# An alpha-and-norm product of its own, an earlier grid reciprocal, and chosen pivots on TensorE in an eigensolver-and-GNN kernel

## The chip, the cores and the metric

The kernel runs on 8 cores of one Trainium2 chip. Each core runs the same program on its 16 of the 128 batch entries and repeats the work on the 128x128 adjacency matrix by itself. The metric is the device time in microseconds of the slowest core, the median of the runs.

## The reference, cut to what matters

```python
def L0(features, A, W1, b1, W2, b2):
    deg = sum(A, 0) + sum(A, 1) - diagonal(A)
    d = where(deg > 0, rsqrt(deg), 0)
    L_norm = d[:, None] * (diag(deg) - A) * d[None, :]
    _, U = eigh(L_norm)                       # 128 x 128
    agg = einsum('mn,bnd->bmd', U.T, features)
    return einsum('nm,bmd->bnd', U, relu(agg @ W1 + b1) @ W2 + b2)

h = relu(layernorm(x));  x = x + L0(h, adj, ...)
h = relu(layernorm(x));  x = x + L1(h, adj, ...)   # two graph layers, four short LSTMs
```

`x` is 128 x 128 x 128 in float32 (batch, node, feature). The change touches only the eigendecomposition of `L_norm`.

## The kernel before, in words

There is no compiler's schedule and no planner: each engine has its own program, an instruction list in the order of the Python text, and the engines meet at counting semaphores (`wait_ge`, `then_inc`). All engines keep their order, so an instruction that waits holds up all that is queued behind it on its engine.

The stages on each core are: loading and constants; the normalised Laplacian (to about 11 us); a Householder reduction of it to tridiagonal form, one step for each `k` from 0 to `STEPS` - 1 = 125 (to about 298 us); a coarse search for the eigenvalues on a grid, counting negative pivots; two finer counting passes (`LOCAL_PASSES`), each 64 rows from both ends towards the middle, with `SHIFTS` = 10 shifts for each eigenvalue; eigenvectors from a twisted factorisation; three refinements; then the dense layers and the LSTMs. Row `i` of a tile belongs to partition `i`, and in the search each partition looks for its own eigenvalue.

One step `k` (with `w` = `k` + 1) of the Householder loop does the following.

- TensorE: the row product of `x_col` with the identity (`bank[0]`, columns `w` to `N`, where column `w` gives alpha and column `N` the squared norm); warm products of constants that keep the clock up (`keep_warm`); after `a_ready`, `A x` as a column (`bank[2]`) and as a row (`bank[1]`); warm products; after `v_ready`, the product of `V`'s column with `A` (`bank[3]`, `av_psum`); warm products; now and then a piece of set-up work.
- ScalarE: the root of the norm (`sigma`), the copy of the whole row from PSUM (`row_copied`), `inv_below`, `y_scaled` (behind `col_psum`), `pab`, `x_row_tau` (the row times `tau`) and `p_betas`, then set-up work.
- VectorE, in this order: reciprocal of `sigma` (L1298), `beta`, `den`, alpha + beta (L1304), `tau` (L1306), `q_col`, the product over the row that gives `m_col` (L1312), the next `x_col`, `k_col`, `B`, `tu`, `grid_step`, the update of `A` (columns `w` + 1 to `N`), statistics and set-up. The short ones written through `stt` have line L1134.
- GpSimd, in this order: `V[:, k]` behind `beta_ready` (L458), `ab` behind `a_ready` (L460), `tx` behind `tau_ready` (L463), then `grid_row(k - 5)` in two instructions (L445 and L447), which uses the reciprocal of the step before, then pieces of diagonals and masks.

`grid_step(k)` (L1228) is VectorE's half of the grid: for `k` from `GRID_LAG` = 5 it waits for `grid_pivot` from GpSimd's L447 of the same step and takes the reciprocal of 16 columns; every eighth step it also counts. The update of `A` stands directly behind it:

```python
dve.wait_ge(tu_parts, 2 * (k + 1))
stt(tu, tx, k_col, pab, ALU.mult, ALU.subtract).then_inc(update_parts, 1)
grid_step(k)
dve.wait_ge(update_parts, 3 * (k + 1))
stt(A[:, w + 1:N], x_row_tau[:, w + 1:N], tu, B[:, w + 1:N], ALU.mult, ALU.subtract).then_inc(a_ready, 1)
```

After the second counting pass each partition has chosen one of its ten shifts (`chosen`, one-hot). GpSimd clamps all `pivots` (128 x 1280), multiplies them by `chosen` and adds the ten parts up in 18 instructions (L516, L517, L522), to give the inner pivots `q_fwd` and `q_bwd`; meanwhile VectorE computes `d_less_lam` (L1449) and runs the outer half of the twisted factorisation, 64 turns of four 128x1 instructions (L1454, L1456 and two of L1134), and waits for `pivots_chosen` only behind it. ScalarE's `early_signs_of(1)` (L652) counts signs of the second pass's early rows, and GpSimd's `early_counted` (L513) hands that to VectorE.

## Time and profile before

| | |
|---|---|
| median of 3 runs | 567.07 us (561.6 to 574.81) |
| the profiled execution | 562.96 us |
| its span on the slowest core (core 0) | 561.1 us |
| spans of the other cores | 554.9 to 557.8 us |
| TensorE busy on core 0 | 450.4 us |
| VectorE busy | 471.3 us |
| ScalarE busy | 333.4 us |
| GpSimd busy | 229.9 us |
| mean granted clock of TensorE on core 0 | 0.904 of full speed |

All rows are of core 0. Times in rows are microseconds from the start of the span. PE is TensorE, PEld its weight load, DVE VectorE, ACT ScalarE, POOL GpSimd. L12 is line 12 of the kernel. "<-" in brackets at the end of a timeline row names what the engine sat idle for. Durations of neighbours on one engine overlap, so the distance from start to start is what an instruction costs its queue.

### The profile page before, as it was taken

To read this page: it belongs to the slowest core of one execution; us is meant where nothing else is said; L and a number is where in the kernel's file an instruction comes from. 1 tells how busy PE (TensorE), PEld (TensorE's weight loads), DVE (VectorE), ACT (ScalarE), POOL (GpSimd) and SP (SyncE) were. 2 spreads that over 40 slices of the span, in tenths; PEclk is the share of its full clock that TensorE was granted. 3 is DMA by queue.
4 is the path that set the end of the run, shared out by engine and by line. 5 is a ranking of instruction groups with operands and counts; after the bars stand their busy time and mean duration, and the time that the engine had idled before them with its cause. 6 is when DMAs were issued, how large, how long until landed. Compare 5 with 4: busy or idle time off the path is not lost.

```text
span 561.1 us, 11058 instructions; the slowest of 8 cores (554.9 to 561.1 us)
## 1 busy us (share of the span) xinstructions
PE 450.4 (80%) x2571; PEld 278.4 (50%) x2571; DVE 471.3 (84%) x2884; ACT 333.4 (59%) x1357; POOL 229.9 (41%) x847
## 2 busy tenths in 40 slices
PE   8998988999999999999994730770038999999996
PEld 4555555766666555555552620260014656445564
DVE  5999999799988888888888999997997583876665
ACT  3887766578887777777772417753001246876653
POOL 4477766566677777767776100004304000000000
PEclk9999999699999999999997775755559999999999
DMA  5300000000000000000000000000000000000002
GB/s 162 90 1 2 2 1 3 0 2 2 1 2 2 1 2 2 1 3 2 2 1 2 1 0 1 2 1 1 1 1 0 2 1 0 1 0 2 0 1 75
DMA packets 6105, 5.24 MB, mean 9 GB/s; under 512 B 244, under 2 KB 5016, under 8 KB 6040
## 3 DMA queue, kind: packets, MB, share of 16 engines
q1 hardware_dynamic: 6040, 4.54, 2.9%
q8 instruction: 20, 0.33, 0.3%
q14 instruction: 45, 0.37, 0.2%
HBM read 3.49 MB, written 1.05 MB: 8 GB/s over the span
## 4 chain that ended last, share of the span: by engine, by line
DVE 40%; PE 27%; POOL 19%; issue 8%; ACT 4%; POOLq 0%; DVEq 0%; ACTq 0%
PE bank L808 27%; DVE work L1134 13%; POOL work L458 6%; POOL grid_next_part L445 5%; DVE grid_recip L1228 5%; DVE step_cols L1134 5%; POOL late_cols L463 4%; POOL grid_pivots L447 3%; DVE work L1298 2%; DVE work L1398 1%; DVE work L1400 1%; DVE work L1456 1%; DVE work L1312 1%; ACT normal_turned L696 1%; ACT sign_scratch L652 1%
## 5 line engine op out<-in xcount | busy, mean ns | idle before, releaser
L808 PE MATMUL bank<-ones,warm_weights 128*128 128x512 f16 (+2 forms) x734 | 214.7, 368 | 39.6 <-DVE work L1134 38.5
L808 PE MATMUL bank<-work 128*128 128x1 f32 (+46 forms) x672 | 126.8, 285 | 15.2 <-DVE work L1134 8.0
L808 PEld LDWEIGHTS bank<-work 128*128 128x128 f32 x672 | 98.1, 194 | 72.4 <-DVE work L1134 48.8
L808 PEld LDWEIGHTS bank<-ones,warm_weights 128*128 128x128 f16 x734 | 84.0, 129 | 55.8 <-issue 45.0
L1134 DVE SCALAR_TENSOR_TENSOR work<-work 128x10 f32<-128x10 f32 (+6 forms) x421 | 90.1, 252 | 11.0 <-ACT work L786 10.5
L622 ACT ACTIVATE step_cols<-bank,ident_tiny,step_cols 128x1 f32<-128x1 f32 x126 | 44.3, 351 | 12.5 <-PE bank L808 0.7
L619 ACT ACTIVATE step_cols<-below,work 128x1 f32<-128x1 f32 x126 | 37.1, 294 | 23.6 <-DVE work L1298 20.1
L808 PE MATMUL bank<-H,split_weights 128*128 128x256 f16 (+2 forms) x198 | 47.6, 396 | 0.0
L777 ACT ACTIVATE work<-bank,bias_cols,sign_tmp 128x256 f32<-128x256 f32 (+2 forms) x66 | 37.0, 630 | 14.3 <-PE bank L808 14.0
L445 POOL TENSOR_SCALAR grid_next_part<-grid_recip,work 128x16 f32<-128x16 f32 x120 | 42.8, 356 | 0.1
L458 POOL TENSOR_SCALAR work<-ident,work 128x1 f32<-128x1 f32 x63 | 23.2, 368 | 47.5 <-DVE work L1134 47.3
L626 ACT ACTIVATE normal_turned<-work 128x126 f32<-128x126 f32 (+62 forms) x126 | 42.4, 337 | 0.0
L1228 DVE RECIPROCAL grid_recip<-grid_pivots 128x16 f32<-128x16 f32 x121 | 30.6, 253 | 12.6 <-POOL grid_pivots L447 8.1
L613 ACT ACTIVATE step_cols<-bank 128x1 f32<-128x1 f32 x126 | 21.5, 170 | 29.2 <-PE bank L808 28.8
L624 ACT ACTIVATE step_cols<-bank,late_cols 128x1 f32<-128x1 f32 x126 | 32.9, 261 | 9.5 <-POOL late_cols L460 1.0
L458 POOL TENSOR_SCALAR work<-ident,work,ident_x_odd 128x1 f32<-128x1 f32 x63 | 23.2, 368 | 35.5 <-DVE work L1134 35.4
L808 PEld LDWEIGHTS bank<-ident_x_odd,work 128*128 128x128 f32 x126 | 19.1, 191 | 33.4 <-DVE work L1134 33.1
L463 POOL TENSOR_SCALAR late_cols<-work 128x1 f32<-128x1 f32 x126 | 34.7, 276 | 0.4 <-issue 0.4
L460 POOL TENSOR_SCALAR late_cols<-work 128x1 f32<-128x1 f32 x126 | 34.9, 277 | 0.0
L1134 DVE SCALAR_TENSOR_TENSOR work<-bank,late_cols,work 128x126 f32<-128x126 f32 (+62 forms) x126 | 34.3, 272 | 0.0
L628 ACT ACTIVATE p_betas<-bank,work 128x1 f32<-128x1 f32 x126 | 31.9, 253 | 0.8 <-DVE work L1134 0.2
L808 PEld LDWEIGHTS bank<-H,split_weights 128*128 128x128 f16 x198 | 20.6, 105 | 23.0 <-issue 1.0
(359 smaller groups left out, 1008.8 us busy)
## 6 DMA issues: line engine op xcount, KB each, us to landing
X<-in_x_dram SPq DMA_DIRECT2D x2, 512.0 KB, 8.5
out_dram<-X SPq DMA_DIRECT2D x4, 256.0 KB, 2.4
w<-in_L_gnn_W_dram SPq DMA_DIRECT2D x2, 64.0 KB
wg<-in_L_gnn_Wg_dram SPq DMA_DIRECT2D x2, 64.0 KB
adj_s<-in_adj_dram SPq DMA_DIRECT2D x1, 64.0 KB, 1.9
bias_rows<-in_L_gnn_b_dram SPq DMA_DIRECT2D x2, 0.5 KB
bias_rows<-in_L_gnn_bg_dram SPq DMA_DIRECT2D x2, 0.5 KB
bias_rows<-in_L_gnn_bih_dram SPq DMA_DIRECT2D x1, 8.0 KB
```

Of the source, the lines that this page charges most:

```text
L445: then_pool(pool.tensor_scalar(grid_next_part[:, :], grid_recip[:, :], neg_e2[:, j - 1:j], d_row[:, j:j + 1], ALU.mult, ALU.add))
L458: pool.tensor_scalar(V[:, k:k + 1], ident[:, w:w + 1], beta, x_cols[k % 2], ALU.mult, ALU.add).then_inc(v_ready, 1)
L460: pool.tensor_scalar(ab, A[:, w:w + 1], beta, None, ALU.mult).then_inc(ab_ready, 1)
L463: pool.tensor_scalar(tx, V[:, k:k + 1], tau, None, ALU.mult).then_inc(tx_ready, 1)
L619: A_.activation(inv_below, below[:, w:w + 1], ACT.Copy, scale=inv_sigmas[:, k:k + 1]).then_inc(inv_below_ready, 1)
L622: A_.activation(y_scaled, bank[2][:, 0:1], ACT.Identity, bias=ident_tiny[:, w + 1:w + 2], scale=inv_below).then_inc(x_parts, 1)
L624: A_.activation(pab, bank[2][:, 0:1], ACT.Identity, bias=ab).then_inc(tu_parts, 1)
L626: A_.activation(x_row_tau[:, w + 1:N], x_row[:, w + 1:N], ACT.Copy, scale=taus[:, k:k + 1]).then_inc(update_parts, 1)
L777: A_.activation(unit(gate_slot[a][gi], z), unit(bank[4 * a + gi], z), GATE_FUNC[gi], bias=bias_cols[:, c:c + 1], scale=1.0 if p == 1 else ...
L808: return T.matmul(dst, lhsT, rhs, start=kw.get("start", True), stop=kw.get("stop", True))
L1134: return D.scalar_tensor_tensor(dst, in0, scalar, in1, op0, op1)
L1228: D.reciprocal(grid_recip[:, :], grid_pivots[:, j * GRID:(j + 1) * GRID]).then_inc(grid_recip_ready, 1)
```

## The change

Three things are altered in the eigensolver.

1. The row product is split. A first product of two columns (`w` and `N`) goes to `bank[6]` and gives alpha and the squared norm (`head_psum`); ScalarE takes root and copy from it (`heads`, `head_copied`), and VectorE's short chain reads the copy. A second product gives the columns from `w` + 1 on; ScalarE copies it behind `inv_below` and reports it in `sum_parts`, which counts to three a step now. `x_row_tau` waits for `x_parts` in place of `tau_ready`. What used `bank[6]` before (`radius_row`, set-up rows, a third of the weight transposes) moves to banks 4 and 5. Six semaphores of the Laplacian become two counting ones.
2. `grid_step(k)` stands between the next `x_col` and `k_col` on VectorE.
3. The chosen pivots are selected by ten accumulating fp32 products of TensorE with diagonal matrices of `chosen`, which ScalarE builds and whose result it copies. GpSimd keeps only the clamp, in pieces of 13 rows (130 columns) that run during the second pass, and one of 24 rows (240 columns) behind `chosen_ready`.

```diff
@@ gpsimd @@
+            def clamp_rows(first, end):
+                rows_ = pivots[:, first * SHIFTS:end * SHIFTS]
+                pool.tensor_scalar(rows_, rows_, HUGE, -HUGE, ALU.min, ALU.max).then_inc(pivots_clamped, 1)
             for ps in range(LOCAL_PASSES):
+                if ps == LOCAL_PASSES - 1:
+                    for row in range(CLAMP_ROWS, HALF - LATE + 1, CLAMP_ROWS):
+                        gp.wait_ge(fwd_pivot, ps * HALF + row + 1)
+                        clamp_rows(row - CLAMP_ROWS, row)
+                        gp.wait_ge(bwd_pivot, ps * HALF + row + 1)
+                        clamp_rows(N - row, N - row + CLAMP_ROWS)
                 gp.wait_ge(early_signs, 2 * SHIFTS * (ps + 1))
...
             gp.wait_ge(chosen_ready, 1)
-            then_pool(pool.tensor_scalar(pivots, pivots, HUGE, -HUGE, ALU.min, ALU.max))
-            then_pool(pool.tensor_tensor(pivots_v, pivots_v, chosen.unsqueeze(1).to_broadcast([N, N, SHIFTS]), ALU.mult))
-            inner = ((q_fwd, slice(0, HALF - 1)), (q_bwd, slice(HALF + 1, N)))
-            for i in range(1, SHIFTS):
-                for q_, rows_ in inner:
-                    first = pivots_v[:, rows_, 0] if i == 1 else q_[:, rows_]
-                    then_pool(pool.tensor_tensor(q_[:, rows_], first, pivots_v[:, rows_, i], ALU.add))
-            pool.tensor_copy(sign_tmp[:, 59:60], q_fwd[:, 0:1]).then_inc(pivots_chosen, 1)
+            clamp_rows(HALF - LATE, HALF + LATE)
@@ scalar, step k @@
-                act.wait_ge(row_psum, k + 1)
+                act.wait_ge(head_psum, k + 1)
                 if k < STEPS:
-                    A_.activation(sigma, bank[0][:, N:N + 1], ACT.Sqrt).then_inc(norm_ready, 1)
-                A_.copy(x_row[:, w:N + 1], bank[0][:, w:N + 1]).then_inc(row_copied, 1)
+                    A_.activation(sigma, bank[6][:, 1:2], ACT.Sqrt).then_inc(norm_ready, 1)
+                A_.copy(head, bank[6][:, 0:2]).then_inc(head_copied, 1)
...
                 A_.activation(inv_below, below[:, w:w + 1], ACT.Copy, scale=inv_sigmas[:, k:k + 1]).then_inc(inv_below_ready, 1)
+                act.wait_ge(row_psum, k + 1)
+                A_.copy(x_row[:, w + 1:N], bank[0][:, w + 1:N]).then_inc(sum_parts, 1)
                 act.wait_ge(col_psum, k + 1)
...
-                act.wait_ge(tau_ready, k + 1)
+                act.wait_ge(x_parts, 3 * (k + 1))
                 A_.activation(x_row_tau[:, w + 1:N], x_row[:, w + 1:N], ACT.Copy, scale=taus[:, k:k + 1]).then_inc(update_parts, 1)
@@ scalar, early_signs_of(1) and behind it @@
+                    if ps == LOCAL_PASSES - 1:
+                        act.wait_ge(pivots_clamped, 2 * (HALF - LATE) // CLAMP_ROWS)
...
+            act.wait_ge(chosen_ready, 1)
+            for i in range(SHIFTS):
+                A_.activation(chosen_diag[:, i * N:(i + 1) * N], ident[:, 0:N], ACT.Copy,
+                              scale=chosen[:, i:i + 1]).then_inc(chosen_ready, 1)
+            act.wait_ge(pivots_chosen, 1)
+            A_.copy(q_fwd[:, 0:HALF - 1], bank[3][:, 0:HALF - 1]).then_inc(pivots_chosen, 1)
+            A_.copy(q_bwd[:, HALF + 1:N], bank[3][:, HALF + 1:N]).then_inc(pivots_chosen, 1)
@@ tensor @@
-                    if m >= 12:
-                        pe.wait_ge(blocks_copied, m // 4 - 2)
-                    T.transpose(bank[4 + m // 4 % 3][:, (m % 4) * N:(m % 4 + 1) * N], staged_weights[:, used_blocks[m], :],
+                    if m >= 8:
+                        pe.wait_ge(blocks_copied, m // 4 - 1)
+                    T.transpose(bank[4 + m // 4 % 2][:, (m % 4) * N:(m % 4 + 1) * N], staged_weights[:, used_blocks[m], :],
                                 ident[:, 0:N]).then_inc(blocks_turned, 1)
...
-                mm(bank[0][:, w:N + 1], x_col.to_broadcast([N, N]), ident_x[:, w:N + 1]).then_inc(row_psum, 1)
+                mm(bank[6][:, 0:2], x_col.to_broadcast([N, N]), ident_x[:, w:N + 1:N - w]).then_inc(head_psum, 1)
+                if w + 1 < N:
+                    mm(bank[0][:, w + 1:N], x_col.to_broadcast([N, N]), ident_x[:, w + 1:N]).then_inc(row_psum, 1)
...
+            pe.wait_ge(pivots_clamped, 2 * (HALF - LATE) // CLAMP_ROWS + 1)
+            for i in range(SHIFTS):
+                pe.wait_ge(chosen_ready, i + 2)
+                last = mm(bank[3][:, 0:N], chosen_diag[:, i * N:(i + 1) * N], pivots_v[:, :, i],
+                          start=i == 0, stop=i == SHIFTS - 1)
+            last.then_inc(pivots_chosen, 1)
@@ vector, step k @@
-                alpha, norm2 = x_row[:, w:w + 1], x_row[:, N:N + 1]
+                alpha, norm2 = heads[k % 2][:, 0:1], heads[k % 2][:, 1:2]
...
-                D.tensor_tensor(alpha, alpha, beta, ALU.add).then_inc(sum_parts, 1)
+                D.tensor_tensor(x_row[:, w:w + 1], alpha, beta, ALU.add).then_inc(sum_parts, 1)
...
-                dve.wait_ge(sum_parts, 2 * (k + 1))
+                dve.wait_ge(sum_parts, 3 * (k + 1))
...
                 stt(x_cols[(k + 1) % 2], q_col, m_col, y_scaled, ALU.mult, ALU.subtract).then_inc(x_ready, 1)
+                grid_step(k)
                 dve.wait_ge(av_psum, k + 1)
                 stt(k_col, p_av[:, w:w + 1], beta, m_col, ALU.mult, ALU.add).then_inc(tu_parts, 1)
                 dve.wait_ge(tx_ready, k + 1)
                 stt(B[:, w + 1:N], p_av[:, w + 1:N], tx, A[:, w + 1:N], ALU.mult, ALU.subtract).then_inc(update_parts, 1)
                 dve.wait_ge(tu_parts, 2 * (k + 1))
                 stt(tu, tx, k_col, pab, ALU.mult, ALU.subtract).then_inc(update_parts, 1)
-                grid_step(k)
                 dve.wait_ge(update_parts, 3 * (k + 1))
                 stt(A[:, w + 1:N], x_row_tau[:, w + 1:N], tu, B[:, w + 1:N], ALU.mult, ALU.subtract).then_inc(a_ready, 1)
```

## Rows read from the trace of the kernel before

**Rows 1.** The page: busy time of the engines, and the chain that ended last.
```profile
PE 450.4 (80%) x2571; PEld 278.4 (50%) x2571; DVE 471.3 (84%) x2884; ACT 333.4 (59%) x1357; POOL 229.9 (41%) x847
...
DVE 40%; PE 27%; POOL 19%; issue 8%; ACT 4%; POOLq 0%; DVEq 0%; ACTq 0%
```

**Rows 2.** Windows: length, busy us (instructions) of each engine, granted clock, DMA.
```profile
60.00:99.00 39.00, 34.51 (x206) 21.83 (x205) 36.44 (x237) 26.51 (x127) 25.91 (x101) 1.00 0.01 2
200.00:250.00 50.00, 47.84 (x301) 28.50 (x299) 43.86 (x327) 37.07 (x187) 35.94 (x133) 1.00 0.01 2
```

**Rows 3.** Timeline, all engines: start, duration, engine, line, instruction.
```profile
149.80 0.37 POOL L458 TENSOR_SCALAR work<-ident,work,ident_x_odd 128x1 f32<-128x1 f32 x1 [0.34 <-DVE work L1134]
...
150.66 0.39 POOL L445 TENSOR_SCALAR grid_next_part<-grid_recip,work 128x16 f32<-128x16 f32 x1
...
151.13 0.22 POOL L447 TENSOR_TENSOR grid_pivots<-grid_next_part,grid 128x16 f32<-128x16 f32 x1
...
151.39 0.25 DVE L1228 RECIPROCAL grid_recip<-grid_pivots 128x16 f32<-128x16 f32 x1
151.41 0.17 ACT L613 ACTIVATE step_cols<-bank 128x1 f32<-128x1 f32 x1 [0.31 <-PE bank L808]
...
151.56 0.20 DVE L1134 SCALAR_TENSOR_TENSOR work<-normal_turned,step_cols,work 128x69 f32<-128x69 f32 x1
...
151.75 0.14 DVE L1134 SCALAR_TENSOR_TENSOR work<-work,step_cols 128x1 int32<-128x1 int32 x1
...
152.00 0.37 POOL L458 TENSOR_SCALAR work<-ident,work 128x1 f32<-128x1 f32 x1 [0.48 <-DVE work L1134]
...
152.93 0.22 DVE L1134 SCALAR_TENSOR_TENSOR ident_x_odd<-step_cols,m_row 128x1 f32<-128x1 f32 x1 [0.18 <-ACT step_cols L622]
...
153.07 0.21 DVE L1134 SCALAR_TENSOR_TENSOR step_cols<-bank,work,m_row 128x1 f32<-128x1 f32 x1
```

**Rows 4.** Timeline of a narrow step near the loop's end, VectorE and GpSimd.
```profile
271.64 0.37 POOL L458 TENSOR_SCALAR work<-ident,work,ident_x_odd 128x1 f32<-128x1 f32 x1 [0.28 <-DVE work L1134]
...
272.50 0.21 DVE L1134 SCALAR_TENSOR_TENSOR step_cols<-bank,work,m_row 128x1 f32<-128x1 f32 x1
272.63 0.22 DVE L1134 SCALAR_TENSOR_TENSOR work<-bank,late_cols,work 128x13 f32<-128x13 f32 x1
...
272.77 0.21 DVE L1134 SCALAR_TENSOR_TENSOR step_cols<-late_cols,step_cols 128x1 f32<-128x1 f32 x1
...
272.93 0.22 POOL L447 TENSOR_TENSOR grid_pivots<-grid_next_part,grid 128x16 f32<-128x16 f32 x1
...
273.18 0.25 DVE L1228 RECIPROCAL grid_recip<-grid_pivots 128x16 f32<-128x16 f32 x1 [0.20 <-POOL grid_pivots L447]
```

**Rows 5.** Timeline of a step ahead of the grid rows, VectorE.
```profile
19.25 0.34 DVE L1134 SCALAR_TENSOR_TENSOR work<-bank,late_cols,work 128x123 f32<-128x123 f32 x1
...
19.51 0.21 DVE L1134 SCALAR_TENSOR_TENSOR step_cols<-late_cols,step_cols 128x1 f32<-128x1 f32 x1
...
19.75 0.35 DVE L1134 SCALAR_TENSOR_TENSOR work<-normal_turned,step_cols,work 128x123 f32<-128x123 f32 x1
```

**Rows 6.** Timeline of the counting pass's end and the choice; last row: VectorE's own timeline.
```profile
378.58 0.29 ACT L652 ACTIVATE sign_scratch<-work 128x52 f32<-128x52 f32 x1
...
385.28 0.17 DVE L1432 TENSOR_TENSOR work<-work,count_limits 128x10 f32<-128x10 f32 x1 [3.07 <-POOL count_limits L513]
...
386.40 1.25 POOL L516 TENSOR_SCALAR work<-work 128x1280 f32<-128x1280 f32 x1 [1.22 <-DVE small L1442]
...
386.41 1.32 DVE L1449 TENSOR_SCALAR work<-work,small 128x128 f32<-128x128 f32 x1
...
387.96 2.52 DVE L1134 SCALAR_TENSOR_TENSOR work<-work 128x1 f32<-128x1 f32 x1
```

**Rows 7.** Groups by form on VectorE, 387 to 425 us: busy us, mean ns, idle before.
```profile
L1468 DVE TENSOR_SCALAR work<-work 128x128 f32<-128x128 f32 x1 | 0.2, 228 | 0.1
```

**Rows 8.** Windows, TensorE alone: ahead of the fall, and in it.
```profile
98.00:100.00 2.00, 1.20 (x9) 1.00 0.00 0
102.00:103.00 1.00, 1.00 (x6) 0.50 0.00 0
```

More of the change, by code:

```diff
@@ L56 @@
 LOCAL_PASSES = 2
+CLAMP_ROWS = 13
 HALF = N // 2
@@ L204, in build_program @@
         x_rows = [tile(N + 1) for _ in range(2)]
+        head_cols = sb("head_cols", [N, 4])
+        heads = [head_cols[:, 2 * i:2 * i + 2] for i in range(2)]
         betas, inv_sigmas, quads, taus, signs = tile(), tile(), tile(), tile(), tile(N + 1)
@@ L580, in setup_act @@
                     act.wait_ge(setup_pe, 4)
-                    A_.copy(b2_row[:, :], bank[6][:, 0:N]).then_inc(setup_step, 1)
-                    A_.copy(bg1_row[:, :], bank[6][:, N:2 * N]).then_inc(setup_step, 1)
+                    A_.copy(b2_row[:, :], bank[5][:, 0:N]).then_inc(setup_step, 1)
+                    A_.copy(bg1_row[:, :], bank[5][:, N:2 * N]).then_inc(setup_step, 1)
                 if k == SETUP_AT + 6:
@@ L600, in setup_act @@
                         last = A_.activation(scaled_weights[:, (m - 1) * 512 + h * 2 * N:(m - 1) * 512 + (h + 1) * 2 * N],
-                                             bank[4 + m % 3][:, half], ACT.Copy, scale=w_scale)
+                                             bank[4 + m % 2][:, half], ACT.Copy, scale=w_scale)
                     if h == 1:
@@ L819, in _ @@
             pe.wait_ge(consts, 10)
-            mm(bank[0][:, 0:1], adj_s[:, :], ones[:, 0:1]).then_inc(degree_psum, 1)
+            mm(bank[0][:, 0:1], adj_s[:, :], ones[:, 0:1]).then_inc(laplacian_psum, 1)
             keep_warm(*[CW] * 8)
-            pe.wait_ge(inv_root_ready, 1)
-            mm(p_row, small[:, 6:7].to_broadcast([N, N]), ident[:, 0:N]).then_inc(inv_root_row, 1)
+            pe.wait_ge(laplacian_step, 2)
+            mm(p_row, small[:, 6:7].to_broadcast([N, N]), ident[:, 0:N]).then_inc(laplacian_psum, 1)
             keep_warm(*[CW] * 3)
-            pe.wait_ge(half_lap_ready, 1)
-            T.transpose(p_x, B, ident[:, 0:N]).then_inc(half_lap_T, 1)
+            pe.wait_ge(laplacian_step, 3)
+            T.transpose(p_x, B, ident[:, 0:N]).then_inc(laplacian_psum, 1)
             keep_warm(*[CW] * 5)
@@ L1149, in _ @@
             then(stt(c(2), c(1), -1.0, c(0), ALU.mult, ALU.add))
-            D.tensor_scalar(c(3), c(2), 1.0, None, ALU.add).then_inc(degree_ready, 1)
+            D.tensor_scalar(c(3), c(2), 1.0, None, ALU.add).then_inc(laplacian_step, 1)
             dve.wait_ge(degree_root, 1)
@@ L1341, in _ @@
                             ALU.bitwise_and, ALU.bitwise_or).then_inc(tri_ready, 1)
-            D.tensor_scalar(betas[:, STEPS:STEPS + 1], x_row[:, N - 1:N], -1.0, None, ALU.mult).then_inc(tri_ready, 1)
-            then(D.reciprocal(inv_norm, x_row[:, N:N + 1]))
-            dve.wait_ge(sum_parts, 2 * STEPS + 1)
-            then(D.tensor_tensor(quads[:, STEPS:STEPS + 1], bank[1][:, N - 1:N], x_row[:, N - 1:N], ALU.mult))
+            D.tensor_scalar(betas[:, STEPS:STEPS + 1], last_head[:, 0:1], -1.0, None, ALU.mult).then_inc(tri_ready, 1)
+            then(D.reciprocal(inv_norm, last_head[:, 1:2]))
+            dve.wait_ge(sum_parts, 3 * STEPS + 1)
+            then(D.tensor_tensor(quads[:, STEPS:STEPS + 1], bank[1][:, N - 1:N], last_head[:, 0:1], ALU.mult))
             then(D.tensor_tensor(d_row[:, N - 1:N], quads[:, STEPS:STEPS + 1], inv_norm, ALU.mult))
```

50 lines of the change are left out of this document (26 added, 24 removed).

## Prediction

> **What bounds the kernel now.** I read the page first: on the slowest core VectorE is busy 84% of the span and TensorE 80%, so neither share alone names the limit, and the chain that ended last mixes VectorE 40%, TensorE 27% and GpSimd 19% [rows 1]. That 19% on an engine that is busy only 41% says that GpSimd is waited for. The windows by stage then show where the time is: the loop over `k` fills the span from about 11 to 298 us, half of everything, 2.3 us for each of its 126 steps, with TensorE at full clock but for one stretch [rows 2]. So I opened the timeline of single steps.
>
> The step with `k` = 57 reads so [rows 3]. GpSimd starts `V` (L458) at 149.80; `ab` and `tx` follow it without a gap, then the two instructions of the grid row at 150.66 (L445) and 151.13 (L447), the last ending at 151.35. VectorE's grid reciprocal (L1228) starts at 151.39, 0.04 us behind. After it come the update of `A` at 151.56 and, past sigma's reciprocal, `beta` (the int32 instruction) at 151.75, ending 151.89; GpSimd's next `V`, which waits for `beta`, starts at 152.00. Added up, 1.55 + 0.04 + 0.17 + 0.19 + 0.14 + 0.11 = 2.20 us, and that is the whole step (149.80 to 152.00). GpSimd's five instructions and VectorE's few from the reciprocal to `beta` are a closed ring, and it is the bound. In a narrow step near the end it is plainer still: `tu` is issued at 272.77, the pivot lands at 273.15, the reciprocal runs at 273.18 with 0.20 us idle put down to L447 [rows 4]. The 0.04 is no accident of two steps: of 118 pairs of L447 and L1228 between 25 and 295 us, each read in this way, 113 have the reciprocal 0.03 to 0.04 us behind L447's end, and four of the other five lie in or at the half-clock stretch below.
>
> **The change part by part.**
>
> *The reciprocal between x_col and k.* It is moved past `k_col`, `B` and `tu` in VectorE's queue, and these then stand behind its wait for `grid_pivot`. But nothing of GpSimd's side moves: the pivot still comes 1.55 us behind the start of `V`. In the next step `x_col` starts 0.93 us behind `V` (152.93 against 152.00) and `k_col` 1.07 behind (153.07) [rows 3]. The reciprocal can't run before 1.55 + 0.04 = 1.59. So VectorE stands still for some 0.5 us, and who waits for that is `k_col`, `B`, `tu`, the update of `A`, then sigma's reciprocal and `beta`, and through `beta` GpSimd's next `V`. The ring now holds three more instructions. Each by its start to the next start: `k_col` to `B` 0.13 (272.50 to 272.63) and `B` to `tu` 0.14 in a narrow step [rows 4]; `B` to `tu` 0.26 in a wide one (19.25 to 19.51), and `tu` to `A` 0.24 (19.51 to 19.75) where no reciprocal stands between them, as in the first five steps [rows 5]. This last one is a dependency, not a width, so I take it for all. The 0.17 from reciprocal to `A` becomes 0.17 from reciprocal to `k_col`. Added per step: 0.13 + 0.26 + 0.24 = 0.63 wide, 0.13 + 0.14 + 0.24 = 0.51 narrow, 0.57 in the mean. Its lower end, were `tu` to wait for nothing, is 0.4; above it nothing is left to add but what TensorE does (below). It applies to `k` from 5 on, 121 steps. I leave out the three steps at half clock (about 3.2 us each), which have room for it: 118 x 0.57 = **+67.3 us**.
> The rows show one more thing at this place: L445 lasts 0.39 us in the step of rows 3, where VectorE has instructions beside it, and the way from `V` to the pivot is 1.55 in the middle steps against 1.51 in the narrow ones. In the new order VectorE stands still while L445 and L447 run. The sum keeps today's way.
> The Trainium skill, page SBUF — State Buffer, section "SBUF: two separate sides", says that VectorE and GpSimd hold a shared port pair exclusively, for a whole instruction, when the VectorE instruction has two SBUF inputs. By that rule the new order, with VectorE silent, would shorten GpSimd's way to 1.51 everywhere: some 0.02 a step in the mean, 2 us in all. No row of this trace isolates it.
>
> *Alpha and norm first.* The row's product is split in two. `beta` may start when two columns are copied, not 70 to 126. Today sigma's root is issued at 151.41 and `beta` at 151.75, queued closely behind `A` at 151.56 [rows 3]. ScalarE's part just keeps up; in the new order `A` is half a microsecond later while `x_col` is not, so what is won is waiting: worth 0. It costs TensorE one more fp32 product a step, an estimated 0.3 us: of 2.16 us busy in each of some 16 steps from 60 to 99 us [rows 2], 1920 warm columns are 0.8 at 2.4 GHz, and four fp32 products share the rest. ScalarE gets one more copy, and `x_row_tau` waits for `x_parts` now, behind the product over the row. All of it is covered by the 0.5 us in which VectorE stands still. Uncovered it would be at most 0.3 a step. Moving bank 6's users to bank 5 and renaming the semaphores of the Laplacian alter no wait that is met late: the transposes with two banks in place of three ask for a copy made two steps earlier. 0.
>
> *Chosen pivots on TensorE.* Here is a real gain. While GpSimd's clamp of 1280 columns (1.25 us) and the product behind it run, VectorE's L1449 takes 1.32 us where the same shape takes 0.23 at L1468 [rows 6, 7], and the 128x1 instruction behind it 2.52 us where the 128x1 one of rows 5 takes 0.21 [rows 5, 6]. Stall: 1.1 + 2.3 = 3.4 us, and by the ~0.1 us here and there behind it perhaps 3.8. In its place come eight clamps of 130 columns in the second counting pass and one of 240 at its end. VectorE is idle 3.07 us at the end of that pass [rows 6], waiting for the counts of ScalarE's signs; eight clamps at up to 0.3 us of stall fit (2.4), and the clamps' last release (row 52, about 375 us by an even pace through the pass) is ahead of ScalarE's start on the signs at 378.58 [rows 6]. Uncovered they would cost 2.4. The ninth, by its share of the 1.25 us, costs up to 0.3. Ten fp32 products at half clock and twelve ScalarE instructions end before 400 and are wanted at about 420; 20 us hide them. Net **-3.3 us**.
>
> Sum: 562.96 us is the profiled execution's own time (span 561.1 and 1.9 around it). 562.96 + 67.3 - 3.3 = 627.0. The median of the runs is 567.07, 0.7% above that execution: 627.0 x 567.07 / 562.96 = 631.6. Rounded, **630 us**.
>
> **The rivals.**
> *The clock falls (slower still).* TensorE has the same work in a longer step. Over 60 to 99 us it is busy 34.51 of 39.00 at full clock; after a stretch with 1.20 of 2.00 busy the granted clock went to its lower level (0.50, 1.2 GHz) and stayed there for some 10 us, with the three steps of 3.2 us [rows 2, 8]. New steps there would be 2.45 + 0.6 = 3.05 us with 2.16 + 0.3 of TensorE work, so TensorE is idle for longer than now. At the lower clock a step is TensorE's: 3.25 + 0.3 = 3.55, 0.5 above 3.05. All of `k` 5 to 60 so: +27 us, 658. For it: one core had it before. Against it: in the later steps TensorE is busy 47.84 of 50.00 [rows 2], 2.05 a step, and (2.05 + 0.3) / 2.7 leaves it busy 87%. Chance 0.12.
> *GpSimd's recorded ends are late.* If L447's result is there when it is issued and not 0.2 us later, every step is 0.2 cheaper: 118 x 0.37 = 43.7, and 607 in the end. Against it stand the 113 reciprocals 0.04 behind the recorded end. Chance 0.06.
> The Trainium skill, page Perfetto Trace Analysis, section "GPSIMD Engine Instruction", advises to treat GpSimd spans as unreliable and to time by start-to-start spacing; by that advice this rival would gain weight, but VectorE's starts are records of another engine and the trace goes by them.
> *Faster.* The move takes 0.17 us out between `tu` and `A`, and alpha comes about 0.1 earlier. If the pivot were in place when `x_col` is issued, the ring through `A`, `col_psum`, `y_scaled` and `x_col` would set the step, and it would lose some 0.12: 121 x 0.12 = 15, with the 3.3 some 548. It decides from the point where the pivot comes 1.07 us or less behind `V`; it now comes at 1.51 to 1.55. The same end is reached if something frees GpSimd that I have not seen. Chance 0.08.
> *No difference.* The wait is half hidden and pays back what the rest gives: 567. Chance 0.04.
>
> **How the numbers follow.** The forecast has 0.70. Slower in total 0.70 + 0.12 + 0.06 = 0.88; within 2% (about what a measurement of this kernel can tell from no change) 0.04; faster 0.08. The range takes in the late-ends rival and the wide-stage clock: 605 to 660.
>
> **What the new profile would show.** The reciprocal (now between `x_col` and `k_col`) 0.04 behind L447 with VectorE idle about 0.4 to 0.5 us before it in nearly every step; steps of 2.65 to 2.75 us late, 2.9 early; `V` to pivot still 1.51 to 1.55; the loop ending near 365 us in place of 298; the granted clock 1.0 in the loop. L1449 near 0.25 us and no 2.5 us instruction in the twisted loop, which gets 2 to 3 us shorter. I would be wrong if the pivot were found ready, which would need GpSimd's chain to start earlier than `beta`, or if `tu` to `A` were not 0.24.

## The result, and the profile after

The new kernel takes 687.99 us (median of 4 runs, 683.35 to 693.43) against 570.64 (4 runs, 561.6 to 574.81) for the kernel before: a ratio of 1.2165, with an interval of 1.1963 to 1.2367. It is slower, by 117 us of the medians, where the forecast was 630 with a range that ended at 660. The direction was right and the size was not. Some executions of most kernels here are one to three per cent slower because cores of one die show a lower clock; the ratios leave these out, the medians take them in, and the profiled execution of the new kernel is such a one, so its rows are read for what a step costs at either clock and not for the total.

The page of the profiled execution: busy times, the granted clock of TensorE in 40 slices (in tenths), and the chain that ended last.
```profile
PE 586.9 (85%) x2843; PEld 420.3 (61%) x2843; DVE 484.8 (70%) x2884; ACT 345.4 (50%) x1495; POOL 219.8 (32%) x835
...
PEclk9579999655555996555555555555775699999999
...
PE 58%; DVE 27%; POOL 7%; issue 3%; DMA 2%; SPq 1%; ACT 1%; POOLq 0%; DVEq 0%
```
VectorE was the first engine of the chain with 40%, TensorE had 27% and GpSimd 19% [rows 1]. Now TensorE has 58% and GpSimd 7%. The forecast ring was one of GpSimd and VectorE, so this line alone says that something else sets most steps. The line of the clock points to it: a slice is 17.3 us, the loop ends in the 25th, and the ninth to thirteenth and the seventeenth to 25th are fives, half speed, and the second is one too, where the loop had been at full speed but for one stretch.

The cores differ by when they fell: over the eight, 46 to 78 of the 125 steps are long ones at the lower clock. Span and mean granted clock of the shortest and the longest:
```profile
core 5: 661.0 us, clock 0.789
...
core 7: 690.6 us, clock 0.720
```

Windows of the slowest core: length, busy us (instructions) of each engine from TensorE to GpSimd, granted clock, DMA.
```profile
60.00:100.00 40.00, 32.05 (x200) 21.52 (x200) 30.54 (x195) 23.04 (x122) 23.04 (x89) 1.00 0.00 1
150.00:200.00 50.00, 50.00 (x212) 40.07 (x211) 29.93 (x187) 24.75 (x124) 20.14 (x76) 0.50 0.00 1
262.00:266.00 4.00, 3.04 (x20) 2.21 (x21) 3.20 (x22) 2.34 (x12) 2.15 (x8) 0.96 0.00 0
266.00:270.00 4.00, 4.00 (x20) 3.26 (x19) 2.38 (x18) 2.00 (x12) 2.34 (x9) 0.50 0.00 0
...
266.00:431.00 165.00, 165.00 (x699) 130.91 (x698) 96.17 (x658) 78.10 (x418) 71.61 (x269) 0.50 0.00 1
```
The first is to be held against the first of [rows 2]: TensorE busy 80% of it in place of 88%. The third and the fourth lie on either side of a fall: busy 3.04 of 4.00 us ahead of it, then the whole of the time at 0.50 (1.2 GHz), with the same 20 instructions. From there to the end of the loop, 165 us on (last row), TensorE is recorded busy without a gap and the clock stays down. A busy share near 100% in such a record isn't TensorE at its peak, though; e9 below shows how little it says.

A step at full clock, in the timeline of all engines:
```profile
246.23 0.36 POOL L462 TENSOR_SCALAR work<-ident,work,ident_x_odd 128x1 f32<-128x1 f32 x1 [1.19 <-DVE work L1162]
...
247.00 0.22 DVE L1162 SCALAR_TENSOR_TENSOR work<-step_cols,m_row 128x1 f32<-128x1 f32 x1
...
247.54 0.22 POOL L451 TENSOR_TENSOR grid_pivots<-grid_next_part,grid 128x16 f32<-128x16 f32 x1
...
247.80 0.25 DVE L1256 RECIPROCAL grid_recip<-grid_pivots 128x16 f32<-128x16 f32 x1 [0.57 <-POOL grid_pivots L451]
...
247.97 0.12 DVE L1162 SCALAR_TENSOR_TENSOR step_cols<-bank,work,m_row 128x1 f32<-128x1 f32 x1
...
248.20 0.21 DVE L1162 SCALAR_TENSOR_TENSOR step_cols<-late_cols,step_cols 128x1 f32<-128x1 f32 x1
...
248.44 0.28 DVE L1162 SCALAR_TENSOR_TENSOR work<-normal_turned,step_cols,work 128x55 f32<-128x55 f32 x1
...
248.95 0.37 POOL L462 TENSOR_SCALAR work<-ident,work 128x1 f32<-128x1 f32 x1 [1.19 <-DVE work L1162]
```
This is the step that was forecast. `V` at 246.23, the pivot at 247.76, the reciprocal 0.04 us behind it after 0.57 us of waiting, then `k_col` (247.97), `B`, `tu` (248.20), 0.24 to `A`, `beta`, and the next `V` 2.72 us after the last.

A step at half clock, late in the loop:
```profile
394.76 0.22 DVE L1162 SCALAR_TENSOR_TENSOR ident_x_odd<-step_cols,m_row 128x1 f32<-128x1 f32 x1
394.81 1.01 PE L826 MATMUL bank<-ones,warm_weights 128*128 128x512 f16 x2
394.90 0.24 DVE L1256 RECIPROCAL grid_recip<-grid_pivots 128x16 f32<-128x16 f32 x1
...
395.62 0.87 PE L826 MATMUL bank<-ident_x_odd 128*128 128x2 f32 x4
...
396.08 0.17 ACT L620 ACTIVATE step_cols<-bank 128x1 f32<-128x1 f32 x1 [0.80 <-PE bank L826]
...
396.33 1.01 PE L826 MATMUL bank<-ones,warm_weights 128*128 128x512 f16 x2
...
396.61 0.37 POOL L462 TENSOR_SCALAR work<-ident,work,ident_x_odd 128x1 f32<-128x1 f32 x1 [1.99 <-DVE work L1162]
...
397.13 0.42 PE L826 MATMUL bank<-ident_x_odd,work 128*128 128x1 f32 x2
...
398.04 0.17 DVE L1340 CUSTOM_DVE_ANT_0 work<-bank,work 128x12 f32<-128x12 f32 x1 [0.82 <-PE bank L826]
...
398.25 0.22 DVE L1162 SCALAR_TENSOR_TENSOR work<-step_cols,m_row 128x1 f32<-128x1 f32 x1
```
Here the reciprocal comes right behind `x_col` and waits for nobody: the pivot is long there. The step, 394.76 to 398.25, is 3.49 us and is TensorE's. `x_col` is ready at 394.98; the head and the row of the next step (the fp32 product with four parts) are issued at 395.62, behind two warm products of 512 columns that started at 394.81. The next pair of warm products (396.33) stands ahead of the column's product at 397.13. From start to next start the two pairs take 0.81 and 0.80 us and the product of 256 columns about 0.16, so some 1.8 of the 3.49 us go by behind warm products: the filler that is there to hold the clock up now stands in the way of the work.

The chain of waits over 25 to 425 us, longest sums: who waits for whom, total us, times, longest.
```profile
POOL work L462 <- DVE work L1162: 203.9, 119, 2.4
ACT step_cols L620 <- PE bank L826: 66.0, 95, 1.1
DVE work L1340 <- PE bank L826: 64.0, 77, 1.0
...
DVE grid_recip L1256 <- POOL grid_pivots L451: 23.2, 42, 0.8
```
The wait that the forecast put into every step (the last line) is met in 42 steps, those at full clock in this window. In the others the norm (L620) and the row (L1340) wait for TensorE.

The end of the counting passes and the choice:
```profile
510.18 0.67 POOL L515 TENSOR_SCALAR work<-work 128x130 f32<-128x130 f32 x2 [6.33 <-DVE work L1162]
...
510.93 0.29 ACT L663 ACTIVATE sign_scratch<-work 128x52 f32<-128x52 f32 x1 [0.88 <-POOL work L515]
...
519.34 0.39 POOL L515 TENSOR_SCALAR work<-work 128x240 f32<-128x240 f32 x1 [1.68 <-DVE small L1470]
...
519.36 0.45 DVE L1477 TENSOR_SCALAR work<-work,small 128x128 f32<-128x128 f32 x1
...
519.84 0.16 DVE L1482 RECIPROCAL work<-work 128x1 f32<-128x1 f32 x1
```
The two stalled instructions of [rows 6], 1.32 and 2.52 us, are gone: 0.45 (0.25 was forecast, as the clamp of 240 columns runs beside it) and an undisturbed start of the twisted loop at 519.84. From the choice to the reciprocal behind the twisted loop it took 38.6 us (385.9 to 424.5) and takes 35.2 (518.8 to 554.0).

### The profile page after: what moved, and what is told of

It reads as the page before. It is cut to its first block, busy times and chain, and to the rows that moved or that the text cites. A ratio compares the mean times of both kernels' runs of the same rounds, so it can differ in the third digit from the quotient of the medians.

```text
span 690.6 us, 11730 instructions; the slowest of 8 cores (661.0 to 690.6 us)
## 1 busy us (share of the span) xinstructions
PE 586.9 (85%) x2843; PEld 420.3 (61%) x2843; DVE 484.8 (70%) x2884; ACT 345.4 (50%) x1495; POOL 219.8 (32%) x835
## 3 DMA queue, kind: packets, MB, share of 16 engines
HBM read 3.49 MB, written 1.05 MB: 7 GB/s over the span
## 4 chain that ended last, share of the span: by engine, by line
PE 58%; DVE 27%; POOL 7%; issue 3%; DMA 2%; SPq 1%; ACT 1%; POOLq 0%; DVEq 0%
PE bank L826 58%; DVE work L1162 11%; DVE work L1426 2%; DVE work L1428 2%; POOL work L462 2%; POOL grid_next_part L449 2%; DMA staged<-in_L_gnn_Whh_dram 2%; POOL late_cols L467 2%; DVE grid_recip L1256 2%; POOL grid_pivots L451 1%; DVE work L1484 1%; DVE step_cols L1162 1%; PE bank L874 1%; DVE work L1482 1%; DVE ln_stats L1610 1%
## 5 line engine op out<-in xcount | busy, mean ns | idle before, releaser
L826 PE MATMUL bank<-ones,warm_weights 128*128 128x512 f16 (+2 forms) x734 | 288.7, 478 | 23.8 <-DVE work L1162 21.3
L826 PEld LDWEIGHTS bank<-work 128*128 128x128 f32 x798 | 174.7, 282 | 65.7 <-DVE work L1162 33.3
L826 PE MATMUL bank<-work 128*128 128x2 f32 (+40 forms) x798 | 176.7, 330 | 17.0 <-DVE work L1162 11.7
L826 PEld LDWEIGHTS bank<-ones,warm_weights 128*128 128x128 f16 x734 | 111.6, 167 | 39.4 <-issue 26.4
L1340 DVE CUSTOM_DVE_ANT_0 work<-bank,work 128x127 f32<-128x127 f32 (+62 forms) x126 | 27.9, 222 | 67.2 <-PE bank L826 67.2
L826 PEld LDWEIGHTS bank<-ident_x_odd 128*128 128x128 f32 x252 | 54.6, 281 | 17.4 <-DVE ident_x_odd L1162 12.3
L620 ACT ACTIVATE step_cols<-bank 128x1 f32<-128x1 f32 x126 | 21.5, 171 | 74.3 <-PE bank L826 72.3
L826 PE MATMUL bank<-ident_x_odd 128*128 128x2 f32 x252 | 51.0, 316 | 0.0
L1326 DVE RECIPROCAL work<-step_cols 128x1 f32<-128x1 f32 x126 | 20.1, 159 | 40.3 <-ACT step_cols L620 40.2
L449 POOL TENSOR_SCALAR grid_next_part<-grid_recip,work 128x16 f32<-128x16 f32 x120 | 41.7, 347 | 0.1
L1162 DVE SCALAR_TENSOR_TENSOR work<-normal_turned,step_cols,work 128x126 f32<-128x126 f32 (+62 forms) x126 | 35.9, 285 | 4.5
L826 PE MATMUL bank<-work,ident_x_odd 128*128 128x126 f32 (+62 forms) x126 | 35.8, 374 | 0.0
```

The source lines that it names most:

```text
L449: then_pool(pool.tensor_scalar(grid_next_part[:, :], grid_recip[:, :], neg_e2[:, j - 1:j], d_row[:, j:j + 1], ALU.mult, ALU.add))
L620: A_.activation(sigma, bank[6][:, 1:2], ACT.Sqrt).then_inc(norm_ready, 1)
L826: return T.matmul(dst, lhsT, rhs, start=kw.get("start", True), stop=kw.get("stop", True))
L1162: return D.scalar_tensor_tensor(dst, in0, scalar, in1, op0, op1)
L1326: D.reciprocal(inv_sigma, sigma).then_inc(inv_sigma_ready, 1)
L1340: D.tensor_tensor_reduce(scratch[:, w:N], p_rowx[:, w:N], x_row[:, w:N], 1.0, 0.0, ALU.mult, ALU.add, m_col).then_inc(x_parts, 1)
```

## The experiments

Eleven kernels; the last three stand further down. Ratios are against the kernel before on the same chip, with their intervals; the chips differ between groups of kernels, so two kernels are best compared by their ratios. Spans and clocks are of one profiled execution each. "Loop" is the time from the first step's `V` to the last one's on one core, 286.3 us on core 0 in the kernel before (10.62 to 296.93) and 282.8 to 284.4 on its other cores.

| kernel | us | ratio | loop | clock, cores |
|---|---|---|---|---|
| the change | 687.99 | 1.2165 | 421.2 core 7, 390.4 core 5 | 0.720 to 0.792 |
| e1, grid reciprocal put back | 563.07 | 0.9927 | 281.4 | 0.883 to 0.917 |
| e2, grid reciprocal moved alone | 651.57 | 1.1524 | 374.7 | 0.777 to 0.795 |
| e3, choice alone | 565.96 | 1.0022 | 283.1 core 5 | 0.876 to 0.918 |
| e4, head products alone | 566.62 | 0.9988 | 284.1 core 5 | 0.902 to 0.912 |
| e5, one warm product more | 632.13 | 1.1197 | 350.2 core 0 | 0.878 to 0.927 |
| e6, no warm products | 624.14 | 1.1108 | 349.7 | 0.612 to 0.644 |
| e7, grid reciprocal one step late | 547.22 | 0.9679 | 274.7 core 5, six others 271.1 to 272.3 | 0.906 to 0.916 |
| e8, as e7 without head products | 553.85 | 0.9761 | 275.6 to 276.7 | 0.906 to 0.917 |

**Undoing and doing one part alone.** e1 is the new kernel with the grid reciprocal where it was:
```diff
-                grid_step(k)        # between x_col and k_col
                 dve.wait_ge(av_psum, k + 1)
...
+                grid_step(k)        # between tu and the update of A
                 dve.wait_ge(update_parts, 3 * (k + 1))
```
Expected:

> The changed kernel with the grid reciprocal back between tu and the update of A; the split row product and the selection by TensorE stay. Theory A (the moved reciprocal lengthens GpSimd's ring by 0.57 us a step, and the idle time this gives TensorE lets its clock fall, which makes the rest of the loss): steps of 2.1 to 2.3 us again, clock near 0.9, total 557 to 565, some 3 us under the kernel before. Theory B (the extra fp32 product of the split row loads TensorE and that is what costs): 660 to 690, since the product is still there. Theory C (half and half): about 620.

Measured 563.07 us (10 runs, 557.72 to 568.91), ratio 0.9927 (0.9853 to 1.0002). The whole loss goes with the move; the other two parts together are at least no loss (the interval just reaches no change).

e2 is the kernel before with the opposite edit, the move alone. Expected:

> The kernel before with the one edit that the grid reciprocal stands between x_col and k_col. Theory A: full-clock steps of 2.7 (late) to 3.05 us (wide), the reciprocal 0.04 us behind GpSimd's pivot, and long stretches at half clock; at half clock a step lacks the added fp32 product and is 3.2 to 3.3 us, not 3.5 to 3.8, so the total is 650 to 680, under the changed kernel. If the clock held: 628. Theory B: 620 to 635 with a clock near 0.9. Theory C as B.

Measured 651.57 us (5 runs, 650.0 to 661.11), ratio 1.1524 (1.1416 to 1.1631). By the ratios the move alone costs some 86 us and the whole change some 122, so the move alone costs 19 more than the ring's +67 and 36 less than the whole change. A window and two `V` in a row at half clock, slowest core:
```profile
300.00:350.00 50.00, 50.00 (x212) 38.04 (x211) 34.22 (x229) 25.37 (x130) 25.26 (x95) 0.50 0.00 1
```
```profile
320.75 0.37 POOL L458 TENSOR_SCALAR work<-ident,work 128x1 f32<-128x1 f32 x1 [1.58 <-DVE work L1134]
...
323.85 0.36 POOL L458 TENSOR_SCALAR work<-ident,work,ident_x_odd 128x1 f32<-128x1 f32 x1 [1.27 <-DVE work L1134]
```
Its clock falls too, so the fall isn't owed to the head products. But its late steps at half clock are 3.06 to 3.25 us where the new kernel's are 3.49 to 3.65. TensorE is recorded busy throughout in both, and the split of the row product, with its copies and waits, is all that sets the two loops apart: it costs some 0.4 us in every such step, and the added fp32 product is the part of it that TensorE has to do. That is what "covered" in the forecast was worth once the clock was down.

e3 and e4 are the kernel before with one other part of the change each: e3 the clamps and the choice on TensorE, e4 the split product with its copies. Their core:
```diff
-            then_pool(pool.tensor_scalar(pivots, pivots, HUGE, -HUGE, ALU.min, ALU.max))   # e3, with the GpSimd sums behind it
+            clamp_rows(HALF - LATE, HALF + LATE)
```
```diff
-                mm(bank[0][:, w:N + 1], x_col.to_broadcast([N, N]), ident_x[:, w:N + 1]).then_inc(row_psum, 1)   # e4
+                mm(bank[6][:, 0:2], x_col.to_broadcast([N, N]), ident_x[:, w:N + 1:N - w]).then_inc(head_psum, 1)
+                if w + 1 < N:
+                    mm(bank[0][:, w + 1:N], x_col.to_broadcast([N, N]), ident_x[:, w + 1:N]).then_inc(row_psum, 1)
```
Expected:

> The kernel before with the clamps in pieces and the selection by TensorE alone. All theories: 3 to 4 us faster (ratio 0.994), L1449 near 0.25 us in place of 1.32, no 2.5 us instruction behind it, the second counting pass no longer by more than its 3.07 us of idle time. If the eight clamps cost more than the idle time covers, or the signs wait for them: 0 to 3 us slower.

> The kernel before with the split row product alone (and the banks that go with it). Theory A: no gain and no loss beyond 5 us, as GpSimd's ring stays the bound at 2.1 to 2.3 us a step and does not contain the row product. Theory B: 20 us and more slower, up to 680, with steps set by TensorE. Theory C: about 600.

Measured: e3 565.96 us (11 runs), ratio 1.0022 (0.995 to 1.0093); e4 566.62 us (10 runs), ratio 0.9988 (0.9884 to 1.0093). In e3's trace the stage from the choice on is 35.3 us in place of 38.6, so the 3.3 us are there, and yet the total doesn't show them, where 3 to 4 were expected. They are lost only in the slowest core: the median over all cores and executions is 555.5 us in e3 against 558.6 in the kernel before on the same chip, 3.1 less (e4 556.7, 1.9 less). What the slowest core adds comes at the dense end of the kernel. The same window on e3's slowest core (5) and on core 0:
```profile
460.00:480.00 20.00, 19.11 (x60) 9.37 (x59) 8.35 (x14) 15.27 (x25) 0.00 (x0) 0.81 0.00 1
```
```profile
460.00:480.00 20.00, 19.09 (x70) 8.68 (x69) 11.03 (x19) 16.26 (x27) 0.00 (x0) 1.00 0.00 1
```
Two cores of one die have a granted clock of 0.81 there and end at 561.8 us; the others, at 1.00, end at 552.0 to 556.8. The time is that of the slowest core. In e1 it is cores 2 and 3 (562.3 and 564.1, against 550.9 to 553.7). What sets it off was not tested.

**Ring or clock.** Two rivals for the 58 us above the forecast: the steps at half clock, or a ring longer than reckoned. e5 adds warm work and e6 takes all of it out of the loop (warm products are filler; their results are used nowhere).
```diff
-                keep_warm(*warm_row)
+                keep_warm(*warm_row, CW)      # e5: 512 columns more in each step
```
```diff
-                keep_warm(*warm_row)          # e6: these three lines left out
...
-                keep_warm(*warm_prod)
...
-                keep_warm(*warm_av)
```
Expected of e5:

> The changed kernel with one more 512-column warm product a step, behind those of the row, where TensorE is idle 0.40 us at full clock. Theory A (ring plus clock): TensorE's clock stays at full for most of the loop, steps of 2.71 to 3.05 us throughout, total 625 to 645; what the changed kernel lies above that (some 50 us) is the clock's share. Rival D (the clock falls whatever the warm products do, for the length of the steps or for power): half-clock steps remain and get 0.4 us longer still, total 700 to 730.

Measured 632.13 us (628.2 to 643.11), ratio 1.1197 (1.1122 to 1.1273). More work for TensorE makes the kernel some 55 us faster than the change as it was made. On six cores the clock held through the loop and they end at 618.2 to 622.9; two fell late, for the last 14 and the last six steps. Core 5, which is the slowest, before and after its fall:
```profile
100.00:200.00 100.00, 88.74 (x582) 60.77 (x583) 76.15 (x507) 62.46 (x324) 55.41 (x209) 1.00 0.01 2
```
```profile
330.00:375.00 45.00, 45.00 (x184) 33.27 (x184) 23.25 (x163) 18.96 (x104) 17.38 (x65) 0.50 0.00 1
```
Its steps are 3.9 us there against 2.6 on the cores that stayed up.

Expected of e6:

> The changed kernel without any warm product in the Householder loop (they compute nothing of the result). TensorE is at half clock all through the loop. Theory A: at half clock a step is long because x_col's products queue behind warm products of 512 columns that take 0.43 us each; without them even half clock leaves GpSimd's ring as the bound, steps of 2.7 to 3.05 us, total 625 to 640. Rival E (the fp32 products themselves at half clock are the cost): steps stay near 3.2 to 3.5 us, total 670 to 690.

Measured 624.14 us (623.98 to 630.87), ratio 1.1108 (1.103 to 1.1186). Here the clock is at its lower level through the whole loop, and the kernel is some 60 us faster than the new one by the ratios (64 by the medians). Its window, and a step of it:
```profile
100.00:200.00 100.00, 96.25 (x374) 82.33 (x375) 79.49 (x508) 64.69 (x324) 54.55 (x209) 0.50 0.00 1
```
```profile
248.65 0.37 POOL L462 TENSOR_SCALAR work<-ident,work,ident_x_odd 128x1 f32<-128x1 f32 x1 [1.17 <-DVE work L1159]
...
251.31 0.37 POOL L462 TENSOR_SCALAR work<-ident,work 128x1 f32<-128x1 f32 x1 [1.16 <-DVE work L1159]
...
252.59 0.22 POOL L451 TENSOR_TENSOR grid_pivots<-grid_next_part,grid 128x16 f32<-128x16 f32 x1
...
252.85 0.25 DVE L1253 RECIPROCAL grid_recip<-grid_pivots 128x16 f32<-128x16 f32 x1
```
The step is 2.66 us and the reciprocal again 0.04 behind the pivot: with nothing queued ahead of them, the fp32 products are quick enough even at 1.2 GHz, and the ring is the bound. So in a step of this length the lower clock by itself isn't what costs; lower clock and filler together are. Both kernels give the price of the move by itself: loops of 350.2 (e5, core 0) and 349.7 (e6) less 281.4 (e1) are 68.8 and 68.3 us, where 67.3 was forecast.

**Opening the ring.** If the ring is what binds, it helps to take the grid reciprocal one step late, when its pivot has long been ready. e7 is e1 with the reciprocal of the step before ahead of `x_col`; e8 is e3 with the same edit, so without the head products.
```diff
+                grid_step(k - 1)              # between m_col and x_col
                 dve.wait_ge(x_parts, 3 * (k + 1))
...
-                grid_step(k)
...
+            grid_step(STEPS - 1)              # behind the loop
```
Expected:

> The split row and the selection by TensorE, with the grid reciprocal taken one step later, between m_col and the next x_col, so that VectorE reads a pivot that GpSimd finished long before. Theory A: GpSimd's ring is open; the next bound is TensorE (2.05 us busy of 2.14 before, plus the added product) and the ring through A, col_psum, y_scaled and x_col, 1.8 to 2.2 us. Steps of 2.0 to 2.2 us, total 540 to 560. If GpSimd's ring is not what bounds the step: as the kernel before, 563 to 570.

> The kernel before with the selection by TensorE and the grid reciprocal one step later, the row product whole. Theory A: as the run with the split row, but TensorE has one fp32 product less: steps of 1.95 to 2.15 us, total 535 to 555, 0 to 8 us under its twin with the split row. If alpha and norm first are worth something once the ring is open, the twin is the faster one by up to 10 us.

Measured: e7 547.22 us (544.67 to 556.51), ratio 0.9679 (0.9604 to 0.9755), faster than both kernels; e8 553.85 us (549.83 to 561.07), ratio 0.9761 (0.9686 to 0.9836). The core that e7's time goes by, a window and then parts of one step:
```profile
150.00:200.00 50.00, 50.00 (x370) 37.77 (x369) 47.40 (x339) 42.30 (x221) 37.07 (x138) 1.00 0.01 2
```
```profile
200.49 0.37 POOL L462 TENSOR_SCALAR work<-ident,work,ident_x_odd 128x1 f32<-128x1 f32 x1 [0.30 <-DVE work L1162]
...
201.14 0.24 DVE L1256 RECIPROCAL grid_recip<-grid_pivots 128x16 f32<-128x16 f32 x1
...
201.31 0.17 DVE L1162 SCALAR_TENSOR_TENSOR work<-step_cols,m_row 128x1 f32<-128x1 f32 x1
...
201.95 0.32 DVE L1162 SCALAR_TENSOR_TENSOR work<-normal_turned,step_cols,work 128x43 f32<-128x43 f32 x1
201.99 0.22 POOL L451 TENSOR_TENSOR grid_pivots<-grid_next_part,grid 128x16 f32<-128x16 f32 x1
```
The reciprocal runs on the pivot of the step before, and `A` (201.95) starts before GpSimd's last grid instruction does. Steps are 2.0 to 2.1 us in place of 2.1 to 2.2, and TensorE is recorded busy throughout. Only now are the head products worth something: some 4 us, as the loop is 271.1 to 272.3 us on six cores of e7 and 275.6 to 276.7 on those of e8 (by the ratios 4.6, with intervals that overlap). The expectation for e8 leaned the other way.

**What the filler is worth elsewhere.** Three more, on another chip, where the kernel before has a median of 570.7 us (7 runs). Their ratios have no interval: each rests on one to three executions, and on one of the kernel before (566.5). e9 is e7 with less filler, 256 columns fewer in each step from `k` = 36 and 512 fewer from 60; e10 is e7, and e11 the kernel before, with the same three lines left out as in e6.
```diff
-        return (512, 128), (256,), (512, 512)
-    return (512, 512), (256,), (512, 512)
+        return (512, 128), (256,), (512, 256)
+    return (512, 256), (256,), (512, 256)
```
Expected:

> The run with the reciprocal one step later, with 256 warm columns less a step for k from 36 to 59 and 512 less from 60 on. There TensorE was busy 100% of the time in steps of 2.0 to 2.1 us. If TensorE is the bound now: up to 0.2 us less a step in the last 66, 8 to 13 us, total 533 to 540. Rival (the clock does not bear it, as in the changed kernel): stretches of half clock, total 550 to 600.

> The run with the reciprocal one step later, without any warm product in the loop, so at half clock throughout. With the ring of GpSimd open, what is left at half clock is the chain A, col_psum, y_scaled, x_col, k_col, B, tu: some 0.2 to 0.3 us a step over full clock. Total 550 to 575. If the fp32 products at half clock fill the step: 600 and more.

> The kernel before without any warm product in the loop. If GpSimd's ring (2.1 to 2.3 us a step) holds at half clock too, with nothing queued ahead of x_col's products: 565 to 580, nearly as before. If the chain through TensorE's products at half clock is longer than the ring: 585 to 600.

Measured: e9 559.67 us (558.35 to 560.27), ratio 0.987; e10 606.0 (603.95 to 606.24), ratio 1.070; e11 608.95 (600.56 to 609.98), ratio 1.060. e9 met its rival: from 250 to 290 us all eight cores have a granted clock between 0.54 and 0.77, and the trim cost more than it freed. Core 1, TensorE alone, ahead of that and in it:
```profile
200.00:250.00 50.00, 49.71 (x375) 1.00 0.01 2
...
250.00:290.00 40.00, 39.93 (x206) 0.55 0.01 2
```
Two things come out of e9. While its clock is up, its steps from `k` = 60 to 116 are 2.04 us in the mean, against 2.05 in e7, though 512 columns (0.2 us at full clock) are gone from each: the filler doesn't bound e7's step, and TensorE recorded busy for 50.00 of 50.00 us isn't TensorE at its limit. And the clock falls without idle time in the record: on core 0 TensorE is recorded busy for 6.00 of the 6.00 us from 262 to 268, at 1.00, and is at the lower clock from 270 on.

e10 missed its expectation of 550 to 575, and e11 both of its own (565 to 580, or 585 to 600). I had taken from e6 that the lower clock costs little; it cost little there because the longer ring hid it. In e10's waits on the slowest core, 25 to 300 us, GpSimd's grid row waits for the reciprocal, which in this order stands in VectorE's queue behind the row's product, and that one waits for TensorE:
```profile
POOL grid_next_part L449 <- DVE grid_recip L1253: 55.4, 104, 0.8
...
DVE work L1337 <- PE bank L826: 25.0, 103, 0.4
```
So in a loop with steps of 2.0 to 2.3 us the filler earns 34 us by the ratio and 38 by the medians (e11 against before) and more in e7 (some 58 by the ratios of e10 and e7); in one with steps of 2.7 it loses some 60 (the change against e6).

## Why the prediction was wrong

**What bounds the kernel before: right.** The ring through L458, L445, L447, the reciprocal and `beta` was the bound. Opening it (e7, e8) is the only edit that made the loop markedly shorter, by 7 to 12 us; a next bound stands close behind it, and e9 shows that it isn't TensorE's filler. Which one it is stays open.

**The reciprocal's move: right in mechanism and size.** Steps of 2.71 to 2.75 us at `k` 64 to 78 (2.93 to 2.95 in the two with a count), `V` to pivot 1.52 to 1.55 there and 1.50 to 1.52 in most of the wide steps, the reciprocal 0.03 to 0.04 behind it, `tu` to `A` 0.24: as forecast, in the steps at full clock. 68.3 to 68.8 us against the +67.3. The wide steps from `k` = 20 on are 3.05, as the rival on the clock had them, and not "2.9 early". The forecast had VectorE silent while L449 and L451 run. It isn't: in most full-clock steps of core 7 `x_col` starts ahead of L449 and ends beside it. Where it starts 0.07 to 0.09 us ahead (`k` 64 to 74), L449 takes 0.37 or 0.38 us and `V` to pivot 1.53 or 1.54; where nothing of VectorE's overlaps it (`k` 63, 79 and 80, the last two at the lower clock), 0.34 and 1.49 or 1.50. The Trainium skill's rule of an exclusive port (SBUF — State Buffer, "SBUF: two separate sides") would make L449 shorter with VectorE silent. The direction agrees; the size doesn't, with 0.03 to 0.04 us for an overlap of 0.13 to 0.15. The silence that the forecast supposed is not met, so the 2 us that it put beside the sum stay untested.

**The step that failed: the clock, nothing in the sum and a rival of +27 us at most.** The sum left the clock's share at nothing, and the rival "the clock falls" had a chance of 0.12 and a price of +27 us, because I let it act on `k` 5 to 60 only and argued that the later steps keep TensorE 87% busy. They did not keep their clock. On the slowest core 78 of the 125 steps ran at the lower clock: `k` = 2, 4 to 9, 38 to 62, and all from 79 on. The price of a step was off too. The forecast took 3.55 us against 3.05, 0.5 a step, and the rows have 3.58 to 3.61 (`k` 4 to 9), 3.64 to 3.97 (38 to 62) and 3.49 to 3.65 (from 79 on) against 2.3 to 2.9, 2.7 to 3.1 and 2.6 to 2.9 on core 0 of e5, which kept its clock. What it adds on core 7 is 421.2 - 350.2 = 71.0 us, 0.9 a step, and on core 5 390.4 - 350.2 = 40.2, in 47 steps.

The profile had a warning: in the kernel before, TensorE was busy 96% of the late window [rows 2], and the clock had fallen behind a stretch with 1.20 of 2.00 us busy [rows 8]. With a step 0.5 us longer and the same filler, TensorE does less in the same time in every step, and a busy share of 87% reckoned over a whole step was no protection. That filler can turn it either way is shown: e5, the new kernel with 512 columns more in each step, keeps the clock through the loop on six cores, and e9, which is e7 with less filler, loses it on all eight. That it is the idle stretch in each step which does it is not shown, as e9 falls without one in the record. e5 and e6 also show that the clock together with the filler is all that lay above the sum: their ratios, 1.1197 and 1.1108, stand on either side of the forecast's sum, 627.0 / 562.96 = 1.114.

**The head products: right at full clock, wrong at half.** "Covered, 0" holds for e4 (0.9988) and for the full-clock steps. (The estimate of 0.3 us for the product took 1920 warm columns a step from 60 to 99 us; `warm_plan` has 2304 there, and the estimate comes to 0.3 all the same.) At half clock the cover is gone, and the price I gave for that case, "at most 0.3 a step", is 0.4 in the rows. On the slowest cores the loops of the whole change and of the move alone are 421.2 and 374.7 us, 46.5 apart: the head products' own 0.4 in 78 steps is 31, worked out, and the rest is that the new kernel has some 25 half-clock steps more.

**Chosen pivots: right.** -3.3 forecast, 3.4 in the new kernel's trace, 3.3 in e3's. The cover for the eight clamps was tighter than said: ScalarE's signs wait 0.88 us for the last of them (510.93), as it came free earlier than in the kernel before (378.58 [rows 6]). Each of the pairs of clamps in the pass also stretches the VectorE pair beside it, from 0.36 to 0.46 us. VectorE's 3.07 us of idling at the end of the pass are gone in return, so none of it reaches the end.

The ledger against the span of before, 561.1, on core 7: move +68.8, clock +71.0, loop of e1 against before -4.9 (three half-clock steps fewer and an earlier `beta`), choice -3.4, and -2.0 that is left, of which the 3.07 us of VectorE's idling may be the cause: 129.5, which is 690.6 - 561.1.

What stays open: what exactly lets the clock fall, and when. Core 7 falls at `k` = 38 and stays down until 62; core 5 falls at the same step, is back three steps later and falls again only at 81. In the new kernel the rows show idle time in TensorE ahead of each fall, but the like of it ahead of no fall as well (60 to 100 us, busy 32.05 of 40.00, at 1.00), and e9 falls with none.

## What to carry to other kernels

When a step gets longer by a wait, reckon also what the clock of TensorE may do, over the whole loop and not only where it fell before, and don't take a high recorded busy share for safety. Price each step at both clocks, and read from the queue which real products stand behind filler: at the lower clock filler of 512 columns is 0.4 us in front of them. Test filler against none: it was worth 34 us in one of these loops and cost 60 in another. If a ring of two engines binds, look for a link that can lag by one step before you move it about inside the ring.
